# The first block of an adjacency product laid between the quads of a dense layer

## The edit

PE runs quads 0 to 2 of the dense part, then chunk 0, quad 3, chunk 1, and so on to quad 7 and chunk 5; the dense tiles keep to banks 4 to 7. DVE marks chunk `q` behind quad `q` (chunks 0 and 1 among the first twelve tiles), ACT converts in the matching order, and chunk 3 is loaded ahead of x quads 6 and 7. `x_cols` is laid out tile by tile, and the first load brings two tiles. Cut to its core:

```diff
-            sp.dma_start(xT[:, 0, :, 0:P], x_cols[0, :, :, 0:P]).then_inc(first_landed, 16)
-            sp.dma_start(xT[:, 0, :, P:W], x_cols[0, :, :, P:W]).then_inc(xT_landed[0], 16)
+            sp.dma_start(xT[:, 0, 0:2, :, :], x_cols[0, :, 0:2, :, :]).then_inc(first_landed, 16)
+            sp.dma_start(xT[:, 0, 2:C, :, :], x_cols[0, :, 2:C, :, :]).then_inc(xT_landed[0], 16)
...
-            for q in range(4, Q):
-                load_xT(q)
-            for n in range(RAW, CHUNKS):
+            load_xT(4)
+            load_xT(5)
+            load_chunk(3)
+            load_xT(6)
+            load_xT(7)
+            for n in range(RAW + 1, CHUNKS):
                 load_chunk(n)
...
-            for q in range(Q):
+            for t in range(6):
+                high_part(t)
+            convert(0)
+            for t in range(6, 12):
+                high_part(t)
+            convert(1)
+            for q in range(3, Q):
                 for t in range(C * q, C * (q + 1)):
                     high_part(t)
-                if q < RING:
-                    convert(q)
-
-            for n in range(RING, CHUNKS - 6):
+                convert(q - 1)
+
+            for n in range(Q - 1, CHUNKS - 6):
                 convert(n)
...
-                if t >= BANKS:
-                    pe.wait_ge(hid_ready, t - BANKS + 1)
+                if t >= C:
+                    pe.wait_ge(hid_ready, t - C + 1)
                 for k in range(KT):
-                    last = pe.matmul(banks[:, t % BANKS, 0:F], xT[:, q, k, c * P:(c + 1) * P], w0_sb[:, k, :],
+                    last = pe.matmul(banks[:, C + t % C, 0:F], xT[:, q, c, k, :], w0_sb[:, k, :],
...
-            for t in range(T):
+            for t in range(2 * C):
                 hidden(t)
             pe.wait_ge(const_ready, 3)
-            for n in range(CHUNKS - Q):
+            for q in range(2, Q):
+                for t in range(C * q, C * (q + 1)):
+                    hidden(t)
+                chunk0(q - 2, nothing)
+            for n in range(Q - 2, CHUNKS - Q):
                 chunk0(n, nothing)
...
-            for q in range(Q):
+            for t in range(6):
+                hidden(t)
+            mark(0)
+            for t in range(6, 12):
+                hidden(t)
+            mark(1)
+            mark(2)
+            for q in range(3, Q):
                 for t in range(C * q, C * (q + 1)):
                     hidden(t)
-                if q < 6:
-                    mark(q)
-            for n in range(6, CHUNKS):
+                mark(q)
+            for n in range(Q, CHUNKS):
                 mark(n)
                 if n % Q == Q - 1 and n >= 2 * Q - 1 and n < CHUNKS - 1:
                     add_low(n // Q - 1)
```

More of the change, by code:

```diff
@@ L79, in adj_resnorm @@
             "variance", "rstd", "warm")}
-        xT = wide[:, 0:T * F].rearrange("p (q k i) -> p q k i", q=Q, k=KT)
+        xT = wide[:, 0:T * F].rearrange("p (q c k i) -> p q c k i", q=Q, c=C, k=KT)
         x_again = wide[:, 0:T * F].rearrange("p (t f) -> p t f", t=T)
@@ L139, in load_xT @@
             def load_xT(q):
-                sp.dma_start(xT[:, q, :, :], x_cols[q]).then_inc(xT_landed[q], 16)
+                sp.dma_start(xT[:, q, :, :, :], x_cols[q]).then_inc(xT_landed[q], 16)
             def load_chunk(n):
@@ L386, in hidden @@
                     pe.wait_ge(first_landed, 16)
-                elif t == 1 or c == 0:
+                elif t == 2 or c == 0 and q > 0:
                     pe.wait_ge(xT_landed[q], 16)
-                if t >= BANKS:
-                    pe.wait_ge(hid_ready, t - BANKS + 1)
+                if t >= C:
+                    pe.wait_ge(hid_ready, t - C + 1)
                 for k in range(KT):
-                    last = pe.matmul(banks[:, t % BANKS, 0:F], xT[:, q, k, c * P:(c + 1) * P], w0_sb[:, k, :],
+                    last = pe.matmul(banks[:, C + t % C, 0:F], xT[:, q, c, k, :], w0_sb[:, k, :],
                                      start=(k == 0), stop=(k == KT - 1))
@@ L401, in chunk0 @@
                 for i in range(C):
[L402 to L406, removed]
+                    if q == 0 and b > 0:
+                        pe.wait_ge(sum_ready, C * (b - 1) + i + 1)
                     for c in range(C):
@@ L516, in hidden @@
                     dve.wait_ge(split_done, t - HIDS + 1)
-                dve.tensor_tensor(hid[:, t % HIDS, :], banks[:, t % BANKS, 0:F], bias_sb[:, :], ALU.add)\
+                dve.tensor_tensor(hid[:, t % HIDS, :], banks[:, C + t % C, 0:F], bias_sb[:, :], ALU.add)\
                     .then_inc(hid_ready, 1)
@@ L818 @@
         "x": x,
-        "x_cols": x.reshape(Q, P, C, KT, P).transpose(0, 4, 3, 2, 1).reshape(Q, P, KT, W),
+        "x_cols": x.reshape(Q, P, C, KT, P).transpose(0, 4, 2, 3, 1),
         "adj_cols": adj.reshape(Q, P, C, Q, P, C).transpose(0, 3, 4, 5, 2, 1).reshape(Q, Q, P, C, W),
```

## The computation

```python
def _L0_gnn_ref(input_features, adj, W, b):
    A = (adj != 0).astype(input_features.dtype)
    hidden = input_features @ W + b
    deg = jnp.sum(A, axis=0)
    return A @ hidden / deg[:, None]
...
x = _layernorm(x + _L0_gnn_ref(x, adj, L0_gnn_W, L0_gnn_b), axis=-1)
x = _layernorm(x + _L1_gnn_ref(x, adj, L1_gnn_W), axis=-1)
```

## Baseline

| what | value |
|---|---|
| median of 3 runs | 582.46 us (582.39 to 583.52) |
| the profiled execution's own time | 582.81 us |
| span of its profile | 580.9 us |
| PE busy | 549.6 us, 95% |
| DVE busy | 366.6 us, 63% |
| ACT busy | 330.9 us, 57% |
| POOL busy | 99.2 us, 17% |
| mean rate of the transfers | 255 GB/s |

### Its profile

How to read it: one execution, slowest core, us unless ns; L and a number is a source line. 1 busy time by engine, 2 the same in 40 slices (tenths; PEclk the granted TensorE clock), 3 DMA queues, 4 the chain that set the end, 5 groups by cost and what they waited for, 6 DMA issues and landing times.

```text
span 580.9 us, 9223 instructions
## 1 busy us (share of the span) xinstructions
PE 549.6 (95%) x3404; PEld 493.9 (85%) x3404; DVE 366.6 (63%) x1390; ACT 330.9 (57%) x367; POOL 99.2 (17%) x100
## 2 busy tenths in 40 slices
PE   7899999999999999999999999999999999999950
PEld 7778788888888888778888899999999999999940
DVE  3699977957795859899679550267006820486647
ACT  2555555555656555567775785556555755485711
POOL 2570000000000000122497320021002100201011
PEclk9999999999999999999999999999999999999995
DMA  8969897969895858600025378859786878767810
GB/s 315 418 240 402 324 356 292 403 245 388 336 368 230 350 230 335 245 2 0 2 72 208 130 271 333 271 181 357 285 285 219 319 269 286 285 256 284 295 74 36
DMA packets 23101, 148.06 MB, mean 255 GB/s; under 512 B 2448, under 2 KB 3600, under 8 KB 6672
## 3 DMA queue, kind: packets, MB, share of 16 engines
q1 hardware_dynamic: 22640, 147.07, 66.7%
q10 hardware_dynamic: 416, 0.39, 0.3%
HBM read 143.26 MB, written 4.19 MB: 254 GB/s over the span
## 4 chain that ended last, share of the span: by engine, by line
PE 77%; DVE 10%; POOL 4%; DMA 4%; issue 2%; ACT 1%; SPq 0%; POOLq 0%; DVEq 0%; ACTq 0%
PE banks L408 36%; PE banks L432 20%; PE banks L434 20%; DMA raw<-in_adj_cols_dram 4%; POOL feats L220 3%; DVE nodes L555 2%; DVE stats L548 2%; DVE nodes L571 1%; PE banks L392 1%; POOL mx_norm L206 1%; DVE marks L526 1%; PE banks L458 1%; DVE moments L551 1%; POOL triple_roots L206 0%; DVE feats L651 0%
## 5 line engine op out<-in xcount | busy, mean ns | idle before, releaser
L432 PE MATMUL banks<-feats,ring 128*128 128x260 f32 x1024 | 245.2, 284 | 0.9 <-DVE nodes L535 0.9
L408 PE MATMUL banks<-feats,ring 128*128 128x512 f32 x1024 | 246.0, 398 | 0.1
L434 PE MATMUL banks<-feats,ring 128*128 128x256 f32 x1024 | 244.5, 281 | 0.0
L408 PEld LDWEIGHTS banks<-feats,ring 128*128 128x128 f32 x1024 | 191.3, 188 | 43.7 <-issue 0.8
L432 PEld LDWEIGHTS banks<-feats,ring 128*128 128x128 f32 x1024 | 192.9, 188 | 1.5 <-issue 1.3
L434 PEld LDWEIGHTS banks<-feats,ring 128*128 128x128 f32 x1024 | 193.0, 188 | 0.1
L526 DVE TENSOR_SCALAR_CACHE_REDUCE marks<-raw 128x512 uint8<-128x512 f32 x256 | 158.9, 683 | 24.2 <-DMA raw<-in_adj_cols_dram 23.3
L276 ACT ACTIVATE ring<-marks 128x2048 fp32r<-128x2048 uint8 x64 | 122.6, 1916 | 90.1 <-PE banks L408 84.3
L276 ACT ACTIVATE ring<-raw 128x2048 fp32r<-128x2048 f32 x64 | 121.8, 1914 | 61.8 <-PE banks L434 60.4
L707 DVE SCALAR_TENSOR_TENSOR x1T_sb<-wide 128x256 f32<-128x256 f32 x32 | 13.5, 423 | 98.3 <-ACT wide L319 98.0
L206 POOL TENSOR_TENSOR roots<-spread,exponents 128x8 f32<-128x8 f32 x8 | 13.1, 1643 | 226.6 <-DVEq L505 226.6
(11 more groups left out here) (107 smaller groups left out, 335.1 us busy)
## 6 DMA issues: line engine op xcount, KB each, us to landing
raw<-in_adj_cols_dram SPq DMA_DIRECT2D x128, 1024.0 KB, 5.1
wide<-in_x_dram SPq DMA_DIRECT2D x4, 1024.0 KB, 7.7
wide<-in_x_cols_dram SPq DMA_DIRECT2D x7, 512.0 KB, 14.0
out_dram<-nodes SPq DMA_DIRECT2D x7, 512.0 KB, 8.1
out_dram<-nodes SPq DMA_DIRECT2D x2, 256.0 KB, 2.0
wide<-in_x_cols_dram SPq DMA_DIRECT2D x1, 384.0 KB, 5.4
w_sb<-in_w_dram ACTq DMA_DIRECT2D x1, 256.0 KB, 2.8
w_sb<-in_w_dram SPq DMA_DIRECT2D x1, 256.0 KB, 5.2
```

What stands on the lines that cost most here:

```text
L408: last = pe.matmul(acc[:, i, :], ring[:, n % RING, c, i * P:(i + 1) * P], feats[:, C * q + c, 0:2 * F], start=(q == 0 and c == 0), stop=(q ...
L432: pe.matmul(acc[:, i, 0:G], columns, feats[:, t, F:FW], start=(t == 0), stop=False)
L434: last = pe.matmul(acc[:, i, 0:F], columns, feats[:, t, 0:F], start=False, stop=(t == T - 1))
```

## Timing with the edit

The kernel now needs 1.8% more time.

| | before | changed |
|---|---|---|
| median | 582.42 us (581.87 to 583.52, 4 runs) | 592.66 us (592.53 to 595.01, 4 runs) |
| ratio | | 1.0185, 95% interval 1.0165 to 1.0206 |
| span of the profile | 580.9 us | 593.2 us |

The changed kernel is slower by 10.2 us. Its profiled execution was the longest of the four (595.01 us), so its span stands 12.3 us above that of before.

A forecast was written before the change was run, and what follows sets the result against it. PE was taken to set the end: block 1 starting 8.6 to 11.3 us later, the 2.92 us saving already counted, plus 0 to 3 us for the lower clock, gave 593.5 us, range 589.5 to 597.5.

The forecast's parts named there:

- PE sets the end: PE runs almost without pause from 37.4 us to its last matmul, so moving its place there moves the end.
- a wait of 2.92 us in the dense part: PE's wait at 29.90 us for DVE's bias adds, which stood behind a late mark; the change can remove it.
- The decisive step: Hand-over from block 0 to block 1 had no slack: add_low(0) began at 66.71 us, PE took chunk 8 at 67.25.
- Nine marks: DVE's marks 7 to 15, left before add_low(0) once DVE is free at 53.5 us; they end at 75.3 to 78.0.
- The wait: PE, through chunk 7 at about 64.3 us, waits 11.6 to 14.2 us and begins chunk 8 8.6 to 11.3 us later.
- The clock: After the wait before chunk 8, PE should restart at the lower granted clock, costing 0 to 3 us more.
- The gain: PE's dense part loses its 2.92 us wait; nothing else of PE's work shrinks, the same matmuls run in another order.
- the later blocks slack to mark in: In blocks after the first hand-over DVE has slack for its marks, but PE cannot give the time back.
- The strongest way to the other side: DVE's marks done earlier than reckoned, chunk 8 doesn't wait, 2.92 us stay saved: 579.5 us; 5% faster by over 0.2%.

## Afterwards

### Why the prediction was right

Main cause, shown: the change makes PE wait 13.4 us before the first chunk of the adjacency product's second block. That chunk needs the accumulators that DVE empties, DVE's instruction order has the emptying behind mark 15, and the interleaved order lets DVE begin mark 7 only when the last dense tile is through, at 52.9 us; mark 15 then ends at 76.4. Of those 23.5 us DVE waited 0.9 us for transfers. With nothing altered but the places of the emptying in DVE's order (behind marks 10, 20, 29, 38, 47 and 55), the same change took 578.34 us, against 582.56 for the kernel before and 592.66 for the change as made.

Point by point:

- The prediction said that PE sets the end and can't give back what it loses at this place. That held. From the start of the second block to the end of the span it took 513.7 us before and 516.2 us after; the surplus is the clock's.
- It said that the change removes a wait of 2.92 us in the dense part, ended by DVE's bias adds behind a late mark. That held, though the rows it named don't show the mark. In the trace of before, DVE waited 4.73 us for chunk 3, began mark 3 at 26.90 us, and PE resumed at 29.90. In the changed kernel, where chunk 3 is loaded ahead of two quads of x, mark 3 began at 24.20 us without a wait, and PE has no wait in the dense part.
- The decisive step was that the hand-over from the first block to the second, where DVE empties the accumulators for PE, had no slack. It was read from two rows of the kernel before: the emptying began at 66.71 us and PE took up the next block at 67.25. Nine marks from 53.5 us on, at 2.42 to 2.72 us each, were to end between 75.3 and 78.0; they began at 52.9 and ended at 76.4, 2.6 us each. The wait was to be 11.6 to 14.2 us and was 13.4; the block was to begin at 75.9 to 78.5 and began at 76.98.
- The clock was put at 0 to 3 us. It is 2.7 us by the run that kept PE busy through the wait with matmuls that nothing reads (590.95 us): from the start of the second block to the end that one took 513.5 us, 2.7 less than the changed kernel. Both are single traces; the medians, 592.66 and 590.95 us, differ by 1.7 us.
- The gain was sized too small. PE reached the end of the first block at 63.6 us instead of the 64.3 reckoned (67.3 before), and the kernel with the emptying placed to fit gained 4.2 us, where the prediction counted 2.92. The other wait that goes, 1.41 us for the first load of x, is not the missing part: PE's first 48 dense matmuls end at 16.61 us in the kernel before and at 16.67 us in the changed one. The wait is gone from the trace, but PE's first seven dense matmuls now start 0.43 us apart, where later ones start 0.22 us apart. Why isn't settled: with the layout of x alone changed, matmuls of this form started 0.43 us apart where the granted clock was 1.2 GHz, but the profile gives 2.4 GHz for this stretch. From the 48th dense matmul to the end of the first block PE took 50.7 us before and 46.9 us after, 3.8 less. Of these, 2.92 us are the wait and about 0.5 us the 32 matmuls behind it, which came every 234 ns where those ahead of it came every 219; some 0.3 us are not traced further. The new layout of x alone, put on the kernel before, gained nothing (ratio 1.0002, 0.9977 to 1.0026), and PE came to the wait for DVE no sooner (27.15 us against 26.97).
- The prediction gave the later blocks slack to mark in. That held for the changed kernel, but only because the long wait lent DVE the time. With the first emptying alone moved forward, to behind mark 10, the third block waited 5.68 us and the kernel took 586.17 us. With the first one behind mark 10 and the rest behind marks 20 to 52, the last block waited 6.1 us and the kernel took 585.09 us.
- The strongest way to the other side was DVE being done with its marks in time, for 579.5 us. It did not happen in the change as made. Its number is near the 578.34 us of the kernel with the emptying placed to fit, where no block of the first pass waits, though there the marks are no earlier: the emptying no longer stands behind all of them.

The spans of the two profiles differ by 9.7 us up to the second block and by 2.6 us behind it. The changed kernel's is that of its longest execution. Why that execution was 2.3 us longer than the other three isn't settled, since they left no trace. Their mean granted clock was 0.972 to 0.973 against 0.970, which by the two levels is some 2 to 4 us less at the lower one (an estimate); a shorter wait or a sooner rise would both give that.

### What to carry to other kernels

Before work is laid in between on one engine, list what each of the other engines now begins later, and look for the next hand-over that stands behind it in their instruction order: here a wait of 2.92 us was removed from PE and one of 13.4 us made, by marks that were not on PE's path before. An engine's lead over the one that sets the end is a store that several hand-overs draw on. When it shrinks, the releases that sit behind bulk work in an in-order queue may have to move forward with it, and not all by the same amount.

A wait that is gone from the list has not for that reason given its time back. Compare when the same instruction ends in both traces: here the wait of 1.41 us for the first load was gone, and the 48th matmul ended at 16.67 us instead of 16.61.

### What the runs showed of the hardware

- PE waits of 3.50, 4.75, 5.68, 5.83, 6.13 and 13.41 us were each followed by work at a granted clock of 1.2 GHz; the one of 2.92 us in the kernel before was not. Behind 13.41 us the lower level held for about 5.7 us more of work and cost 2.7 us in that trace. Filled with 11.4 us of matmuls that nothing reads, the wait left the clock at 2.4 GHz.
- DVE starts the `add_low` instruction behind mark 15 at 76.42 us although its input from ACT was there at 63.99. The Trainium skill's page "TensorE: Matmul & The Clock Gate", in its opening table, says of VectorE's queue that it is strictly first in, first out. These two times agree.
